# Cross-attention stage with one wide head: three score tiles ahead, products in pieces, one barrier less

### Which function is being tuned?

```python
w1, w2, w3 = (w_sim[:d], w_sim[d:2 * d], w_sim[2 * d:])
Sim = (encoder_hc @ w1)[:, :, None] + (decoder_hq @ w2)[:, None, :] + jnp.einsum('bid,bjd->bij', encoder_hc * w3, decoder_hq) + b_sim[0]
A = jax.nn.softmax(Sim, axis=2)
hq_hat = jnp.einsum('bij,bjd->bid', A, decoder_hq)
Batt = jax.nn.softmax(jnp.max(Sim, axis=2), axis=1)
hc_bar = jnp.einsum('bi,bid->bd', Batt, encoder_hc)[:, None, :]
hc_hat = jnp.broadcast_to(hc_bar, encoder_hc.shape)
feats = jnp.concatenate([encoder_hc, hq_hat, encoder_hc * hq_hat, encoder_hc * hc_hat], axis=-1)
hcq = feats @ W_qv + b_qv
```

### What does the change do?

In Fused, PE runs the scores three tiles ahead: S(0), S(1) and S(2) first, and then for each tile T(i), S(i+3), V(i-1). The scores use banks 0 to 2, the transposes banks 3 and 4, the values banks 5 and 6. Pm has 256 columns, of which the last 102 are cleared once (in place of PT), both transposes are 128 wide, and one copy of 256 columns takes them to PT. On ACT the copy of tile i-1 comes behind the exponential of tile i; on DVE the division of tile i-2 comes behind the maximum of tile i.

The 32 transposes of HQ and the eight copies move from FusedOut into Fused, ahead of the pooled row. The products with hqT are cut into four pieces of 512 columns on each of DVE and POOL and are computed meanwhile. The sum of the weights e_ is taken by a reduction on DVE (es) and one matmul with ones, in place of 16 matmuls. The Meet "7 heads" is gone; the output matmuls wait for w4 and for their piece of the products.

```diff
         for i in range(NT):
-            b, x = i // 8, i % 2
...
+        def scores(i):
+            b = i // 8
+            if i >= 3:
+                e.wait_ge(K.av, ("7 exp", i - 3))
+            for c in range(2):
+                e.matmul(PS[:, i % 3, 0:KC], K.XNT[:, c, 128 * i:128 * i + 128], self.d3[:, c, KC * b:KC * b + KC], start=c == 0, stop=False)
+            e.matmul(PS[:, i % 3, 0:KC], K.ones[0:1, 0:128], self.rr[0:1, KC * b:KC * b + KC], start=False, stop=True).then_inc(K.mm, ("7 s", i))
+
+        def values(i):
+            b, x = i // 8, i % 2
+            e.wait_ge(K.av, ("7 PT", i))
+            if i >= 2:
+                e.wait_ge(K.vv, ("7 HQ", i - 2))
...
+        for i in range(3):
+            scores(i)
         for i in range(NT):
+            x = i % 2
             e.wait_ge(K.av, ("7 exp", i))
             if i >= 2:
-                e.wait_ge(K.av, ("7 PT", i - 2, 1))
...
+                e.wait_ge(K.av, ("7 PT", i - 2))
+            for z in range(2):
+                t = e.transpose(PS[:, 3 + x, 128 * z:128 * z + 128], self.Pm[x][:, 128 * z:128 * z + 128], K.ident)
+            t.then_inc(K.mm, ("7 PT", i))
+            if i + 3 < NT:
+                scores(i + 3)
+            if i >= 1:
+                values(i - 1)
+        values(NT - 1)
+        for k in range(4):
+            for c in range(2):
+                n = 2 * k + c
+                if k == 3:
+                    e.wait_ge(K.vv, ("7 HQ", NT - 1))
+                for j in range(4):
+                    e.wait_ge(K.vv, ("7 HQ", 4 * k + j))
+                    t = e.transpose(PS[:, self.turn_bank(n), 128 * j:128 * j + 128], self.HQ[:, 4 * k + j, 128 * c:128 * c + 128], K.ident)
+                t.then_inc(K.mm, ("7 hqT", k, c))
+        e.wait_ge(K.av, ("7 hqT", 2, 1))
         e.wait_ge(K.av, ("7 e", 1))
...
+        e.wait_ge(K.vv, "7 es")
+        e.matmul(PS[:, 7, 8:10], K.ones, self.es, start=True, stop=True).then_inc(K.mm, "7 pooled")
     def act(self, e):
...
+            e.activation(self.Pm[x][:, 0:KC], PS[:, i % 3, 0:KC], ACT.Exp, bias=self.nm[:, i:i + 1], accum_out=self.sm[:, i:i + 1]).then_inc(K.av, ("7 exp", i))
+            if i >= 1:
+                turned(i - 1)
+        turned(NT - 1)
...
+        back(0)
         e.wait_ge(K.vv, "7 M")
...
+        for k in range(1, 4):
+            back(k)
     def dve(self, e):
...
+            if i == NT - 1:
+                e.wait_ge(vv, ("7 max", NT - 1))
+                e.tensor_reduce(self.ml, self.nm.rearrange("p (b t) -> p b t", b=2), AX.X, ALU.min, negate=True).then_inc(vv, "7 ml")
+            if i >= 2:
+                divided(i - 2)
+        divided(NT - 2)
+        divided(NT - 1)
...
+        product(0)
+        e.wait_ge(K.av, ("7 e", 1))
+        e.tensor_reduce(self.es, self.e_.rearrange("p (b t) -> p b t", b=2), AX.X, ALU.add).then_inc(vv, "7 es")
+        for k in range(1, 4):
+            product(k)
...
     def pool(self, e):
+        for k in range(4):
+            s_ = slice(512 * k, 512 * k + 512)
+            e.wait_ge(K.av, ("7 hqT", k, 0))
+            e.tensor_tensor(self.prod[:, 0, s_], K.XNT[:, 0, s_], self.hqT[:, 0, s_], ALU.mult).then_inc(K.gv, ("7 prod", k))
...
 class FusedOut(Stage):
         for n in range(8):
             b = n // 4
+            e.wait_ge(K.vv, ("7 w4", b, 1))
+            e.wait_ge(K.vv, ("7 prod", n // 2))
+            e.wait_ge(K.gv, ("7 prod", n // 2))
...
-            AddBias(K, "bias7", K.X, f.row[:, 0:256]), f, Meet(K, "7 heads"), FusedOut(K, f)]
+            AddBias(K, "bias7", K.X, f.row[:, 0:256]), f, FusedOut(K, f)]
```

More of the change, by code:

```diff
@@ L2682, in __init__, with turn_bank @@
         self.nm, self.sm, self.ri = take([NT]), take([NT]), take([NT])
-        self.Pm = [take([KC]) for _ in range(2)]
+        self.Pm = [take([256]) for _ in range(2)]
         self.PT = [take([2, 128]) for _ in range(2)]
-        self.ml, self.M, self.e_ = take([2]), take([2]), take([NT])
+        self.ml, self.M, self.e_, self.es = take([2]), take([2]), take([NT]), take([2])
         self.hc, self.sr = take([2, 2]), take([2])
         self.w4 = take([2, 2, D])
+    def turn_bank(self, n):
+        return (0, 1, 2, 3, 4, 7, 5, 6)[n]
     def pe(self, e):
@@ L2691, in pe @@
         for c in range(2):
-            t = e.matmul(PS[0:1, 0, 0:308], self.ws[:, 1, c:c + 1], K.ctxT[:, c, :], start=c == 0, stop=c == 1)
+            t = e.matmul(PS[0:1, 7, 0:308], self.ws[:, 1, c:c + 1], K.ctxT[:, c, :], start=c == 0, stop=c == 1)
         t.then_inc(K.mm, "7 row")
         e.wait_ge(K.vv, "7 row")
-        for i in range(NT):
-            b, x = i // 8, i % 2
[L2697 to L2702, removed]
+        def scores(i):
[5 more added lines that the diff above has]
+            e.matmul(PS[:, i % 3, 0:KC], K.ones[0:1, 0:128], self.rr[0:1, KC * b:KC * b + KC], start=False, stop=True).then_inc(K.mm, ("7 s", i))
@@ new lines, in values @@
+        def values(i):
[3 more added lines that the diff above has]
+                e.wait_ge(K.vv, ("7 HQ", i - 2))
+            e.matmul(PS[:, 5 + x, 0:256], self.PT[x][:, 0, :], self.ct[:, 2 * b, :], start=True, stop=False)
+            e.matmul(PS[:, 5 + x, 0:256], self.PT[x][:, 1, :], self.ct[:, 2 * b + 1, :], start=False, stop=True).then_inc(K.mm, ("7 HQ", i))
+        for i in range(3):
+            scores(i)
+        for i in range(NT):
+            x = i % 2
@@ L2712, in pe @@
-            e.matmul(PS[:, bk + 2, 0:256], self.PT[x][:, 1, :], self.ct[:, 2 * b + 1, :], start=False, stop=True).then_inc(K.mm, ("7 HQ", i))
+                e.wait_ge(K.av, ("7 PT", i - 2))
[7 more added lines that the diff above has]
+        values(NT - 1)
@@ L2713, in pe @@
         e.wait_ge(K.av, ("7 e", 1))
         for b in range(2):
-            for c in range(3):
+            for c in range(2):
                 for k in range(8):
                     i = 8 * b + k
-                    t = e.matmul(PS[:, 3, 4 * b + c:4 * b + c + 1], self.XN[:, i, 128 * c:128 * c + 128] if c < 2 else K.ones, self.e_[:, i:i + 1],
-                                 start=k == 0, stop=k == 7)
-        t.then_inc(K.mm, "7 pooled")
+                    e.matmul(PS[:, 7, 4 * b + c:4 * b + c + 1], self.XN[:, i, 128 * c:128 * c + 128], self.e_[:, i:i + 1], start=k == 0, stop=k == 7)
@@ L2722, in act, with turned @@
+        e.wait_ge(K.vv, "7 es")
+        e.matmul(PS[:, 7, 8:10], K.ones, self.es, start=True, stop=True).then_inc(K.mm, "7 pooled")
     def act(self, e):
         K, PS = self.K, self.K.PS
+        def turned(i):
+            x = i % 2
+            e.wait_ge(K.mm, ("7 PT", i))
+            if i >= 2:
+                e.wait_ge(K.mm, ("7 HQ", i - 2))
+            e.activation(self.PT[x].rearrange("p z n -> p (z n)"), PS[:, 3 + x, 0:256], ACT.Copy).then_inc(K.av, ("7 PT", i))
         for i in range(NT):
@@ L2725, in act @@
             x = i % 2
-            bk = 4 * x
             if i >= 2:
@@ L2729, in act, with back @@
             e.wait_ge(K.vv, ("7 max", i))
[L2730 to L2735, removed]
+            e.activation(self.Pm[x][:, 0:KC], PS[:, i % 3, 0:KC], ACT.Exp, bias=self.nm[:, i:i + 1], accum_out=self.sm[:, i:i + 1]).then_inc(K.av, ("7 exp", i))
+            if i >= 1:
+                turned(i - 1)
+        turned(NT - 1)
+        def back(k):
+            for c in range(2):
+                e.wait_ge(K.mm, ("7 hqT", k, c))
+                e.activation(self.hqT[:, c, 512 * k:512 * k + 512], PS[:, self.turn_bank(2 * k + c), :], ACT.Copy).then_inc(K.av, ("7 hqT", k, c))
+        back(0)
         e.wait_ge(K.vv, "7 M")
@@ L2744, in dve, with divided @@
         e.wait_ge(K.mm, "7 row")
[L2745 to L2749, removed]
+        e.tensor_scalar(self.rr[0:1, :], PS[0:1, 7, 0:308], self.row[0:1, 256:257], None, ALU.add).then_inc(vv, "7 row")
+        def divided(i):
             e.wait_ge(K.av, ("7 exp", i))
@@ L2753, in dve, with product @@
             e.wait_ge(K.mm, ("7 HQ", i))
-            e.tensor_scalar(self.HQ[:, i, :], PS[:, bk + 2, 0:256], self.ri[:, i:i + 1], None, ALU.mult).then_inc(vv, ("7 HQ", i))
-        e.wait_ge(vv, ("7 max", NT - 1))
-        e.tensor_reduce(self.ml, self.nm.rearrange("p (b t) -> p b t", b=2), AX.X, ALU.min, negate=True).then_inc(vv, "7 ml")
+            e.tensor_scalar(self.HQ[:, i, :], PS[:, 5 + i % 2, 0:256], self.ri[:, i:i + 1], None, ALU.mult).then_inc(vv, ("7 HQ", i))
+        for i in range(NT):
+            e.wait_ge(K.mm, ("7 s", i))
+            e.tensor_reduce(self.nm[:, i:i + 1], PS[:, i % 3, 0:KC], AX.X, ALU.max, negate=True).then_inc(vv, ("7 max", i))
+            if i == NT - 1:
+                e.wait_ge(vv, ("7 max", NT - 1))
+                e.tensor_reduce(self.ml, self.nm.rearrange("p (b t) -> p b t", b=2), AX.X, ALU.min, negate=True).then_inc(vv, "7 ml")
+            if i >= 2:
+                divided(i - 2)
+        divided(NT - 2)
+        divided(NT - 1)
         e.wait_ge(K.gv, "7 M")
```

(16 more changed lines are left out.)

### Where does the old version spend its time?

One profiled execution on the slowest core, in us unless ns is written; L12 is line 12 of the kernel. 1 busy time (PEld: TensorE's weight loads), 2 busy tenths in 40 slices (PEclk: granted clock), 3 DMA queues, 4 the chain that ended last, 5 costly groups with the idle time before them and its releaser, 6 DMA issues. The chain is left out here.

```text
span 6507.4 us, 76968 instructions
## 1 busy us (share of the span) xinstructions
PE 5602.9 (86%) x30306; PEld 3077.0 (47%) x30322; DVE 3955.7 (61%) x6866; ACT 2842.7 (44%) x4527; POOL 1750.2 (27%) x1876
## 2 busy tenths in 40 slices
PE   7978999998967989999998779996948879799785
PEld 4434445455444555655565553335824445333354
DVE  5666776765565278879792247752257744788512
ACT  4543444443025165746472136661125545366400
POOL 2302333332032044536271022202042122311012
PEclk9988999998979889989899679997979989799888
DMA  1000000000000000000000010004410000000122
GB/s 49 1 3 1 1 1 1 1 1 20 10 18 8 27 1 1 1 1 1 1 1 1 10 40 1 1 1 149 175 33 1 1 16 1 30 1 1 40 99 85
DMA packets 47912, 135.10 MB, mean 21 GB/s; under 512 B 4822, under 2 KB 31990, under 8 KB 41534
## 3 DMA queue, kind: packets, MB, share of 16 engines
q1 hardware_dynamic: 38094, 77.67, 3.4%
q0 software_dynamic: 9456, 52.50, 2.3%
HBM read 99.42 MB, written 31.20 MB: 20 GB/s over the span
## 5 line engine op out<-in xcount | busy, mean ns | idle before, releaser
L73 PE MATMUL PS<-SC 128*32 128x512 f32 (+13 forms) x14832 | 2817.0, 429 | 148.4 <-ACT SC L79 70.3
L79 ACT ACTIVATE SC<-PS 128x1024 f32<-128x1024 f32 (+9 forms) x2569 | 1933.0, 778 | 2055.0 <-PE PS L73 1671.1
L73 PEld LDWEIGHTS PS<-SC 128*32 128x32 f32 (+7 forms) x14832 | 1218.2, 130 | 1483.6 <-issue 590.7
L94 DVE TENSOR_REDUCE SC<-PS 128x1 f32<-128x512 f32 (+5 forms) x2368 | 1515.6, 680 | 615.5 <-PE PS L73 604.1
L82 POOL TENSOR_TENSOR SC<-SC 128x1024 f32<-128x1024 f32 (+3 forms) x892 | 1190.0, 1344 | 1535.1 <-ACT SC L79 1315.9
L73 PE MATMUL PS<-AR 128*128 128x512 f32 (+8 forms) x4286 | 1221.6, 401 | 70.2 <-DVE SC L82 15.2
L76 PE MATMUL PS<-AR,SC 128*104 128x128 bf16 (+3 forms) x4628 | 539.7, 262 | 519.9 <-DVE SC L85 217.0
L73 PEld LDWEIGHTS PS<-AR 128*128 128x128 f32 (+4 forms) x4286 | 659.7, 178 | 512.4 <-issue 318.9
L73 PE MATMUL PS<-SC,AR 128*128 128x512 f32 (+8 forms) x1952 | 779.8, 526 | 46.2 <-DVE SC L82 20.6
L76 PEld LDWEIGHTS PS<-AR,SC 128*104 128x104 bf16 (+3 forms) x4628 | 416.7, 139 | 735.8 <-issue 420.2
L91 DVE TENSOR_TENSOR_SCAN SC<-SC,PS 128x512 f32<-128x512 f32 x512 | 609.7, 1232 | 4.0 <-ACT SC L79 4.0
(11 more groups left out here) (73 smaller groups left out, 1994.2 us busy)
## 6 DMA issues: line engine op xcount, KB each, us to landing
xg<-AR SPq DMA_DIRECT2D x20, 512.0 KB, 5.7
SC<-in_pk11e SPq DMA_DIRECT2D x8, 1152.0 KB, 6.5
SC<-in_pk11e SPq DMA_DIRECT2D x8, 1028.0 KB, 5.0
SC<-xg SPq DMA_DIRECT2D x23, 256.0 KB, 2.9
yg<-SC SPq DMA_DIRECT2D x23, 256.0 KB, 2.2
SC<-xg SPq DMA_DIRECT2D x8, 512.0 KB, 6.1
yg<-SC SPq DMA_DIRECT2D x8, 512.0 KB, 3.3
AR<-in_pk SPq DMA_DIRECT2D x2, 1562.0 KB, 8.5
```

The source lines that it names most:

```text
L73: return Step(self.real and self.real.matmul(*a, **k))
L79: return Step(self.real and self.real.activation(*a, **k))
L94: return Step(self.real and self.real.tensor_reduce(*a, **k))
```

### How fast was the old version?

| | us |
|---|---|
| median of 3 runs | 6514.86 (6514.36 to 6516.18) |
| the profiled execution, its own time | 6509.22 |
| its span, first to last instruction | 6507.4 |
| stage 7 within the span | about 3612.8 to 3806 |
| mean granted clock of PE over the span | 0.912 |

### Did it help?

Faster: a run takes 1.0% less time than it did.

The changed kernel takes 6443.9 us (median of 4 runs, 6441.3 to 6446.8), the kernel before 6514.6: a ratio of 0.9896, 95% interval 0.9884 to 0.9909, 71 us less. The prediction was 6443 with 6435 to 6462 as its range.

The account below looks back on a forecast made before the run. Bound by the tile chain, its clock and serial work behind it; loop 37.6, turns 4.6, pooled row 10.8, to first output 1.3 make 54.3 us instead of 126.6, 72 less: 6443 us, range 6435 to 6462.

Parts of the forecast that it names:

- What bounds it: Stage 7's loop over 16 tiles, 89.2 us, is bound by each tile's serial chain and the clock; serial work follows.
- The price of a tile and the margin: In the loop, PE needs 2.1 us a tile (bounds 1.9 and 2.5); the 1.65 us chain hides with 0.45 to spare.
- The loop: First scores to last values over 16 tiles: 37.6 us, bounds 33 and 44.
- 5.0 us at the lower level: At the loop's start, the clock stays low for 5.0 us, or 1.2 tiles of 4.1 us, as at the outputs.
- Turns: The 32 transposes and their copies after the loop, until the pooled row can start: 4.6 us, bounds 4.1 and 6.8.
- Pooled row: PE's 66 records after the transposes: 10.8 us, with 4 us at the upper clock level; bounds 7.6 and 14.4.
- To the first output: From pooled row to first output matmul: reciprocal and product, two of four w4 instructions and a hand-over, 1.3 us.
- products: Four pieces each on DVE and POOL, 1.1 us a piece on POOL, hidden behind the pooled row by 5 us.
- The sum: First scores to first output in stage 7: 54.3 us where 126.6 were, 72 us less.
- Rival 1: The clock does not hold in the loop: 6478 us if it stays low, 6465 if it swings; chance 0.14.
- Rival 2: The loop's chain from values to transposes takes 2.8 instead of 1.65 us: 11 us longer, 6454; chance 0.10.
- Rival 3: Nothing overlaps in the loop, a tile is one chain of 7.0 us: 8 us slower, 6523; chance 0.02.

Follow-up runs that it names:

- one_behind: Changed kernel with one edit: on DVE the division of tile i-1, not i-2, stands behind the maximum of tile i; 6490.6 us.
- k128: Changed kernel with 128 rows instead of one in the scores' third matmul, 127 of them zeros, same sums; 6435.2 us.
- rest_only: Changed kernel with the loop of the kernel before; turns, products in pieces, 66 pooled-row records and no barrier stay new; 6490.0 us.
- early: Changed kernel with 128 rows in the scores' third matmul, and the column term and its row computed before the layernorm's barrier; 6427.5 us.
- two_ahead: Changed kernel with the scores two tiles ahead instead of three; one run, 6449.5 us.

### Why was the prediction right?

**What bounds it** held. The loop was the chain of one tile and the clock that went with it: with the chain put out of the way PE is 99% busy, and one_behind, which exposes that chain again, gives the whole gain of the loop back.

**The price of a tile and the margin.** 2.26 us instead of 2.1, with the hidden chain at about 1.5 us instead of 1.65. The part that was short is S: it takes 1.07 us from its start to that of the values (3656.04 to 3657.11) instead of 0.93, while V has 0.97 and the two transposes 0.22, as priced. My 2.1 stood between bounds of 1.9 and 2.5; the 0.39 that the partly filled weight load costs is in every tile, and k128 shows the lower bound, 1.87, without it.

**The loop** is the term that was mis-sized: 37.6 predicted, 43.9 measured, at the edge of its upper bound of 44. The step that was off is "5.0 us at the lower level", taken from the outputs. The clock needed 15.2 us here, and the loop of before had shown the same 15.2 for its first rise: the nearer row was there and I took the farther one. The 10 us more at half the speed cost about 5 us, and the longer rounds the rest. Busy time of PE in the profile did not tell this: PE was full in those 15 us. k128 shows that the few rows of the scores' third matmul were the reason, and not its count of instructions or the wait on any engine; by what way they hold the clock down stays open. The loop's lower bound was also added up wrongly: 5.0 + 14.8 x 1.9 + 1.5 is 34.6, not 33.

**Turns** 3.9 instead of 4.6, all at 1.00; the rule of the Trainium skill (TensorE: Matmul & The Clock Gate, section Part 4: PE-mode transpose) that transposes don't bring the full clock could not be seen here, since the loop had brought it already. In rest_only the turns followed a loop at the lower level and the clock rose during them, but values ran just ahead of them, so that this does not test the rule either. **Pooled row** 9.8 instead of 10.8: the clock fell 5 us into it, I had taken 4. **To the first output** 1.41 instead of 1.3. The **products** were hidden, but by less: POOL's ended 3.3 us before the pooled row's end, where the prediction had 5, and 4.8 before the first output. They began not with the first copy but 4 us after it (last section), took 1.35 us each instead of 1.1, and ended 10.4 us after the last values; the pooled row ended 13.7 us after them and not 15. DVE's took 0.69 us each; in k128, where the fourth began just after POOL's first, it took 1.67. That the two products of before "did not run side by side" is not what the earlier trace rows show: both were at work from 3754.87 to 3758.93, and DVE's was the slower one.

**The sum** was 54.3 and came out as 59.0. The median still met the forecast within 1 us: the medians lie 71 us apart, where the stage of the profiled executions is 68 us shorter. The difference comes from elsewhere in the kernel and from the scatter of single runs, so the close hit is luck of the size of a few us, inside the range.

**The rivals.** Rival 1, the clock that does not hold, was half right: it held to the end of the loop once it had come, but came 10 us late. Rival 2's chain did not stick out; one_behind is what it looks like, and it is far dearer than the 11 us that I gave it, because the clock also stayed at the lower level there. Rival 3 did not occur; one_behind's 5.9 us a round is the nearest to its 7.0.

### What carries over to other kernels?

Before reordering a loop, write out which wait of which engine must be covered by which round, down to the place of one instruction in another engine's stream: a division one tile too early cost 47 us. Don't price a loop's start by the clock's rise elsewhere: here matmuls with 1 or 32 rows between full ones stopped the weight loads ahead of them and behind them, and filling them with rows of zeros took 10.7 us off the loop, of which 8.0 were left at the first output. When work between a barrier and the first matmul waits for VectorE, see whether GpSimd is at work at the same time, and move the small instructions ahead of it.

### What did the runs show of the hardware that I had not expected?

In every trace with products behind it, ten in all, POOL began its next instruction only 7.1 to 7.8 us after the start of the reduction over partitions, although the profile gives that 0.38 us and its result can be used at once: in the kernel before, the exponentials that need it ran at 3725.03, 0.6 us after its start. The reduction in the kernel before, and in the changed kernel:

```profile
3724.42 0.38 POOL L112 PARTITION_ALL_REDUCE SC<-SC  x1 [85.81 <-DVE SC L94]
```
```profile
3678.57 0.38 POOL L112 PARTITION_ALL_REDUCE SC<-SC  x1 [37.38 <-DVE SC L103]
```

POOL's first product came at 3686.03, 7.5 us later, though its input had been there since about 3682; in k128 it was 7.2 us (3666.08 to 3673.32), in early 7.7 (3657.61 to 3665.33). Here the pooled row hides it. I did not try what happens without the reduction, so its cause stays open.

A clock that stays at 0.50 with PE busy throughout for 15 us (99% for 22 us in two_ahead), and for 62 us at 78% in one_behind, is the other. The kernel before got to 1.00 after 15.2 us at 72%: in these traces busy time of PE by itself did not tell whether the upper level would come.
